# Edge network normalised in one PSUM bank, attention logits in PSUM, stores of turned-back rows from SyncE's queue

## The edit

The normalisation of a layer loses its batches: one product with the 128x128 matrix `bones` puts the variance sums, already spread, over the bank `pR` that the layer's own product lies in; ScalarE takes the logarithm out of it and writes the exponential back into it, 512 wide, and VectorE multiplies from there. The variance of layer c-1 and the product of layer c follow each other in step c. In the gat passes the turned sources alternate between two banks (the second is the one that the batches used), and VectorE writes the rectified logits over them, where they lay in SBUF. In all five passes the stores of turned-back rows are issued by SyncE, five steps behind its loads, instead of by ScalarE.

```diff
...
@@ mlp_product
-            need(pe, "mlp_kept", mlp_before(kind, it, m))
+            need(pe, "mlp_scaled", mlp_before(kind, it, m))
...
@@ mlp_keep
-            need(act, "mlp_variances", mlp_before(kind, it, m))
+            need(act, "mlp_rooted", mlp_before(kind, it, m))
...
@@ mlp_variance (batch_logs, batch_roots, batch_turn, batch_keep, mlp_spread removed)
-            for j in range(J):
-                last = pe.matmul(mv[:, column + 2 * j:column + 2 * j + 2], msq[:, T * j:T * j + T],
-                                 bones[:, 0:128:64], start=True, stop=True)
-            last.then_inc(sem("mlp_variances"), 1)
...
+            pe.matmul(mu[:, :], bones, msq[:, :], start=True, stop=True).then_inc(sem("mlp_variances"), 1)
+
+        def mlp_root(act, kind, it, m):
+            act.wait_ge(sem("mlp_variances"), mlp_done(kind, it, m))
+            act.activation(msq[:, :], mu[:, :], ACT.Ln, bias=epsc[:, :], scale=1.0 / D).then_inc(sem("mlp_logged"), 1)
+            act.wait_ge(sem("mlp_logged"), mlp_done(kind, it, m))
+            act.activation(mu[:, :], msq[:, :], ACT.Exp, scale=-0.5).then_inc(sem("mlp_rooted"), 1)
 
         def mlp_scale(dve, kind, it, m):
             u = ring[m % (2 * U)]
-            dve.wait_ge(sem("mlp_spread"), mlp_done(kind, it, m))
-            dve.tensor_tensor(u, u, mspread[:, :], ALU.mult).then_inc(sem("mlp_scaled"), 1)
+            dve.wait_ge(sem("mlp_rooted"), mlp_done(kind, it, m))
+            dve.tensor_tensor(u, u, mu[:, :], ALU.mult).then_inc(sem("mlp_scaled"), 1)
...
@@ mlp_step_act
             if mlp_here(it, c):
                 mlp_keep(act, kind, it, c)
             if c % U == 0 and c > 0:
-                batch_roots(act, kind, it, c // U - 1)
-            if c % U == 1 and c > 2 * U:
-                mlp_stores(act, kind, it, c // U - 2)
+                mlp_gelus(act, kind, it, c // U - 1)
+            if c % U == 1 and c > U:
+                mlp_stores(act, kind, it, c // U - 1)
...
@@ pass_sp
+            def store(it, c):
+                s = c % U
+                sp.wait_ge(sem("evacuated"), 2 * count(kind, it, c))
+                for h in range(2):
+                    sp.dma_start(to[h, ds(B * it + c, 1)].rearrange("a p j f -> p (a j) f"), O[s][:, h, :, :]) \
+                        .then_inc(sem(f"stored{s}"), 16)
...
+                if not (isinstance(it, int) and B * it + c < 5):
+                    store(it, c - 5)
                 if kind in COUNTED:
                     count_store(sp, kind, it, c, -9)
...
@@ pass_pe
+            banks_s = [pS, pV[2]] if gat else [pS, pS]
...
-                need(pe, "combined", n - 1)
-                turn(pS, s, 0, "logits_turned")
+                if gat:
+                    need(pe, "topped", n - 2)
+                else:
+                    need(pe, "combined", n - 1)
+                turn(banks_s[c % 2], s, 0, "logits_turned")
...
-                if gat and c % U == 2 and c > U:
-                    batch_turn(pe, kind, it, c // U - 1)
...
                 if c + 2 < G:
                     turn_targets(it, c + 2)
-                if gat:
-                    mlp_step_pe(pe, kind, it, c, 0)
+                if gat and mlp_here(it, c - 1):
+                    mlp_variance(pe, kind, it, c - 1)
+                if gat and mlp_here(it, c):
+                    mlp_product(pe, kind, it, c)
                 if not first:
                     turn_back(it, c - 1, 0)
-                if gat:
-                    mlp_step_pe(pe, kind, it, c, 1)
...
@@ pass_dve
+                turned = [pS, pV[2]][c % 2] if gat else pS
+                logit = turned if gat else pR
...
-                    dve.scalar_tensor_tensor(sl[:, :], sr[:, :], 0.2, sr[:, :], ALU.mult, ALU.max) \
+                    dve.scalar_tensor_tensor(logit[:, :], combined[:, :], 0.2, combined[:, :], ALU.mult, ALU.max) \
                         .then_inc(sem("logits"), 1)
...
                 dve.tensor_tensor(dl[:, :], logit[:, :], Nx[s][:, 0:W], ALU.subtract) \
                     .then_inc(sem("differences"), 1)
-                if gat:
-                    mlp_step_dve(dve, kind, it, c, 1)
+                if gat and mlp_here(it, c - 1):
+                    mlp_scale(dve, kind, it, c - 1)
...
@@ pass_act
                 act.activation(O[s][:, :, 2 * k:2 * k + 2, :],
                                pN[:, :].rearrange("p (j c f) -> p c j f", j=2, c=2), ACT.Copy) \
                     .then_inc(sem("evacuated"), 1)
-                if k == 1:
-                    act.wait_ge(sem("evacuated"), m)
-                    for h in range(2):
-                        act.dma_start(to[h, ds(B * it + c, 1)].rearrange("a p j f -> p (a j) f"), O[s][:, h, :, :]) \
-                            .then_inc(sem(f"stored{s}"), 16)
...
                     evacuate(it, c - 2, 1)
+                if gat and mlp_here(it, c - 1):
+                    mlp_root(act, kind, it, c - 1)
                 exponentiate(it, c)
...
```

More of the change, by code:

```diff
@@ L251, in build @@
         assert MG % U == 0 and len(LATE) == U and LAG >= 2 * U + 1
-        mu = mspread = pR
-        mv = pV[2][:, 0:U * K]
-        rootT = pV[2][0:U * K, 128:256]
+        mu = pR
         parts = lambda t: [t[:, :, :].rearrange("p t c -> p (t c)")[:, W * j:W * j + W] for j in range(3)]
@@ L260, in build @@
         mx = [early[0:7, W * j:W * j + W] for j in range(U)]
-        picks = early[0:U * K, U * W:U * W + 64 * U * K]
         msq = sb("msq", [128, W])
-        root = sb("root", [128, U * K])
-        roots = sb("roots", [U * K, 128])
         def mlp_here(it, m):
@@ L284, in mlp_lap @@
             return MG // U * order(kind) + it + b // U
-        def batch_before(kind, it, i):
-            return BATCHES * order(kind) + B // U * it + i
         def batch_layers(it, i):
             return LATE if i == BATCHES - 1 else [m for m in range(U * i, U * i + U) if mlp_here(it, m)]
-        def batch_columns(m):
-            return (BATCHES - 1, K * LATE.index(m)) if m in LATE else (m // U, K * (m % U))
         def mlp_load(sp, kind, it, c):
@@ L326, in mlp_keep @@
             act.wait_ge(sem("mlp_kept"), mlp_done(kind, it, m))
-            need(act, "mlp_variances", mlp_before(kind, it, m))
+            need(act, "mlp_rooted", mlp_before(kind, it, m))
             act.activation(msq[:, :], u, ACT.Square).then_inc(sem("mlp_squared"), 1)
         def mlp_variance(pe, kind, it, m):
-            i, column = batch_columns(m)
             pe.wait_ge(sem("mlp_squared"), mlp_done(kind, it, m))
-            need(pe, "mlp_logged", batch_before(kind, it, i))
-            need(pe, "mlp_roots_kept", batch_before(kind, it, i) - (m < G and m % U == 0))
@@ L402, in mlp_stores @@
                         .then_inc(sem(f"mlp_stored{b % U}"), 16)
-        def spread_at(it, c, place):
-            m = c - 5 if c % U == 2 and place == 0 else c - 4 if c % U == 2 or (c % U == 0 and place == 0) else -1
-            return m if mlp_here(it, m) else None
         def last_layer(it, m):
@@ L415, in last_layer @@
             return m
[L417 to L427, removed]
         def mlp_step_act(act, kind, it, c):
[L430 to L433, removed]
             if mlp_here(it, c):
@@ L436, in mlp_step_act @@
             if c % U == 0 and c > 0:
-                batch_roots(act, kind, it, c // U - 1)
-            if c % U == 1 and c > 2 * U:
-                mlp_stores(act, kind, it, c // U - 2)
[L441 to L447, removed]
+                mlp_gelus(act, kind, it, c // U - 1)
+            if c % U == 1 and c > U:
+                mlp_stores(act, kind, it, c // U - 1)
         def mlp_tail_pe(pe, kind):
-            full = G // U - 1
             mlp_variance(pe, kind, 0, G - 1)
[L453 to L457, removed]
             for m in LATE:
@@ L460, in mlp_tail_pe @@
                 mlp_variance(pe, kind, 0, m)
-            batch_turn(pe, kind, 0, full + 1)
-            for m in LATE:
-                mlp_spread(pe, kind, 0, m, LATE[-1])
         def mlp_tail_act(act, kind):
[L466 to L471, removed]
+            mlp_root(act, kind, 0, G - 1)
+            mlp_gelus(act, kind, 0, BATCHES - 2)
+            mlp_stores(act, kind, 0, BATCHES - 2)
             for m in LATE:
                 mlp_keep(act, kind, 0, m)
[L474 to L477, removed]
+                mlp_root(act, kind, 0, m)
+            mlp_gelus(act, kind, 0, BATCHES - 1)
+            mlp_stores(act, kind, 0, BATCHES - 1)
         def mlp_tail_dve(dve, kind):
[L480 to L485, removed]
+            for m in [G - 1] + LATE:
+                mlp_scale(dve, kind, 0, m)
             for q in range(U):
@@ L600, in load_indices @@
                     .then_inc(sem(f"indices{s}"), 16)
+            to = ends.rearrange("(c g j p) f -> c g p j f", c=2, g=G, j=J)
+            def store(it, c):
[4 more added lines that the diff above has]
+                        .then_inc(sem(f"stored{s}"), 16)
             for c in range(U):
```

(25 more changed lines are left out.)

## The computation

```
d = gelu(layer_norm(hood_coords @ Wd1 + bd1, g1, b1))
d = gelu(layer_norm(d @ Wd2 + bd2, g2, b2))
logits = w1[target] - w2[source] + d            # in pt
a = softmax of logits over the edges of a target
out = segment_sum(a * (w3[source] + d), target)
# gat: e = leaky_relu(alpha_s[src] + alpha_d[dst], 0.2), softmax over the edges of dst
```

## Where the time went without the edit

| | |
|---|---|
| time, median of 3 (lowest to highest) | 6803.6 us (6790.6 to 6818.5) |
| profiled execution: time; span | 6804.69 us; 6802.9 us |
| mean granted TensorE clock over the span | 0.801 |
| busy share: PE, PEld, DVE, ACT, POOL | 72%, 52%, 73%, 37%, 64% |
| granted clock, 200 to 1400 us (gat1) and 1600 to 2800 us (gat2) | 0.71, 0.71 |
| granted clock, 3000 to 3900 us (tc1), 4100 to 5000 us (tc2), 5300 to 6100 us (pt) | 0.96, 0.95, 0.81 |
| mean of one ScalarE pass of 128x512 (L897, L904, L914) | 630, 597, 594 ns |
| issues of stores from ScalarE's queue (ends<-rows) | 1020, two in a step |

### Profiler output for the unedited kernel

How to read it: one execution, slowest core, us unless ns; L and a number is a source line. 1 busy time by engine, 2 the same in 40 slices (tenths; PEclk the granted TensorE clock), 3 DMA queues, 4 the chain that set the end, 5 groups by cost and what they waited for, 6 DMA issues and landing times. The chain is left out here.

```text
span 6802.9 us, 102789 instructions
## 1 busy us (share of the span) xinstructions
PE 4887.0 (72%) x23586; PEld 3561.4 (52%) x23586; DVE 4978.1 (73%) x8422; ACT 2530.5 (37%) x4330; POOL 4325.7 (64%) x4380
## 2 busy tenths in 40 slices
PE   1788888846888888457777766777775677777488
PEld 1667676735766676334444433444443455445355
DVE  5777777746777777569998876998996599889711
ACT  0455555534555555323333322333332233333200
POOL 3776767637777766267777657777774677777500
PEclk9677777657767777579999878999997688888799
DMA  5655555525555555157776646676773577777666
GB/s 212 143 147 145 142 144 143 139 56 141 144 144 148 141 143 141 54 131 180 179 182 172 165 119 145 178 183 173 178 180 101 136 191 191 186 185 189 167 229 210
DMA packets 1543547, 1067.59 MB, mean 157 GB/s; under 512 B 746802, under 2 KB 1360184, under 8 KB 1543344
## 3 DMA queue, kind: packets, MB, share of 16 engines
q1 hardware_dynamic: 846236, 486.00, 26.4%
q0 software_dynamic: 140192, 282.81, 18.5%
q10 hardware_dynamic: 556916, 296.64, 14.7%
HBM read 686.65 MB, written 463.12 MB: 169 GB/s over the span
## 5 line engine op out<-in xcount | busy, mean ns | idle before, releaser
L651 POOL DMA_INDIRECT rows<-table,ix x4080 | 4036.7, 989 | 1519.2 <-issue 1229.6
L724 PE MATMUL ps<-cst,den 128*128 128x128 f32 x1224 | 385.8, 334 | 832.3 <-DVE num L876 739.7
L676 PEld LDWEIGHTS ps<-cst,rows 128*128 128x128 f32 x4896 | 671.9, 204 | 457.7 <-issue 457.7
L914 ACT ACTIVATE rows<-ps 128x512 f32<-128x512 f32 x1020 | 605.8, 594 | 819.5 <-PE ps L725 812.8
L897 ACT ACTIVATE arg<-dl 128x512 f32<-128x512 f32 x510 | 321.4, 630 | 1563.1 <-DVE dl L842 1111.1
L801 DVE TENSOR_TENSOR_SCAN ex<-fl,ex,ps 128x512 f32<-128x512 bf16 x510 | 646.4, 1267 | 228.5 <-PE ps L685 228.4
L724 PEld LDWEIGHTS ps<-cst,den 128*128 128x128 f32 x1224 | 197.2, 161 | 1046.8 <-issue 921.0
L676 PE MATMUL ps<-cst,rows 128*128 128x128 f32 x4896 | 741.1, 296 | 0.0
L721 PE MATMUL ps<-cst,den 128*128 128x128 f32 x1632 | 460.2, 376 | 343.9 <-ACT rows L914 209.7
L725 PE MATMUL ps<-cst,num 128*128 128x128 f32 x2040 | 655.5, 332 | 0.0
L876 DVE TENSOR_TENSOR_SCAN num<-ps,num,pv 128x512 f32<-128x512 f32 x510 | 648.9, 1272 | 0.0
(11 more groups left out here) (275 smaller groups left out, 9011.9 us busy)
## 6 DMA issues: line engine op xcount, KB each, us to landing
ends<-rows ACTq DMA_DIRECT2D x1020, 256.0 KB
fl<-flags SPq DMA_DIRECT2D x1020, 128.0 KB
xd<-spread SPq DMA_DIRECT2D x1020, 128.0 KB
counts<-M SPq DMA_DIRECT2D x610, 200.0 KB
rows<-table,ix POOLq DMA_INDIRECT x4080
TT<-counts SPq DMA_DIRECT2D x12, 3200.0 KB, 11.0
rows<-counts SPq DMA_DIRECT2D x12, 3200.0 KB, 11.3
spread<-arg SPq DMA_DIRECT2D x51, 512.0 KB, 10.6
```

The source lines that it names most:

```text
L651: pool.indirect_dma_start(out=Gt[s][:, j, h, :], out_offset=None, in_=table[:, :], in_offset=on_axis0(ix[s][:, k:k + 1])) \
L676: last = pe.matmul(cols, rows, ident, start=False, stop=(j == J - 1))
L724: pe.transpose(out[:, i, :, 1, :], part, ident)
L914: act.activation(O[s][:, :, 2 * k:2 * k + 2, :], pN[:, :].rearrange("p (j c f) -> p c j f", j=2, c=2), ACT.Copy) \
```

## A guess before measuring

TensorE was taken to bound most of a gat step, GpSimd's gathers at full clock and in tc and pt; about 1.0 us more in each of 204 gat steps, +205 us, gave 7010 us, range 6680 to 7260 us.

## On the chip

Slower: a run takes 2.2% more time than it did.

The changed kernel takes 6951.4 us (median of 4 runs, 6935.0 to 6988.1), the kernel before 6811.1 us in the same comparison: a ratio of 1.0218, 95% interval 1.0177 to 1.0259.

What follows compares the result with a forecast made beforehand.

Steps and rivals of the forecast that it cites:

- tc and pt steps are set by the gathers: In tc and pt, GpSimd's gathers set the step, so the moved stores were expected to change nothing.
- a gat step rises from 11.9 to 13.0 us: In the gat passes, serial normalisation adds about 1.0 us in each of 204 steps, +205 us.
- The sum: TensorE's gat step at full clock: 6.0 us of work plus waits of 2.3 and about 0.9 us, 9.2 us.
- 15.2 us at half clock: TensorE's need for a gat step at half clock: 12.0 us of work plus the new waits.
- the floor of 10.8 us from the gathers: GpSimd's gat step, (568 + 234)/67 us less its waits for indices, said to bind at full clock.
- the clock's mix: TensorE's share of time at full clock in the gat passes, taken as 42%, as before.
- the forecast's own formula: Gat step time from both clock shares: 1/(0.42/10.8 + 0.58/15.2) = 13.0 us.
- TensorE's stall behind the GELUs: In gat, a 3.4 us TensorE stall, after which the clock falls, stays and lengthens as the exponential waits too.
- The rival: In gat, less work keeps TensorE at full clock, steps fall to 10.8 us; about 6580 us; over 0.5% faster: chance 0.24.

Runs made afterwards that it cites:

- the slowest of all (7012.7 us): Changed kernel with the next step's source index list loaded ahead of the store of turned-back rows and the count stores in SyncE's step: 7012.7 us, ratio 1.0323.

## Afterwards

### Why the time came out near the forecast, for other reasons

Forecast were 7010 us and a loss; measured were 6951.4 us and a ratio of 1.0218. That the number came near was luck: the whole loss was put in the two attention passes (gat), where there is none, and none was put in tc1, tc2 and pt, where all of it is.

**Main cause.** The stores of turned-back rows stand in SyncE's queue ahead of the count stores, by which tc1, tc2 and pt write their finished edge counts to DRAM. The count stores are therefore issued 6.7 us after a step's first load instead of 4.7 (medians in tc1). VectorE waits for them before it may write the next counts: 149 us more in tc1, tc2 and pt together. In tc1 and tc2 the clock of TensorE is lower too (0.95 to 0.91, 0.97 to 0.91), and VectorE's wait for TensorE's product of the counts grows by 25 and 42 us; in pt it falls by 18. With the count stores issued first the clock is back at 0.98 and 0.96, so the late stores lower it; how was followed in one step only, where TensorE sat idle for 2.94 us behind a late store and its clock then fell. These passes are 193 us longer, the whole span 183.4. With the stores moved alone in the old kernel it took 6971.4 us, ratio 1.0255; with the one order turned round in the changed kernel, count stores first, 6752.0 us, ratio 0.9924.

**That tc and pt steps are set by the gathers, so that nothing was to be expected there from the moved stores: failed.** VectorE sets them: in tc1 before it worked for 945 of 1054 us, and its waits make up the rest. The queue that the stores went to was not looked at: a store that nobody waits for soon stood ahead of two with a close deadline. VectorE already waited 11, 7 and 29 us for the count stores in tc1, tc2 and pt before, which said that they had little slack.

**That a gat step rises from 11.9 to 13.0 us, +205 us: failed.** The sum put 6.0 us of TensorE work and 3.2 us of new waits in a step at full clock, but took GpSimd's 10.8 us there as the longer, and 15.2 us at half clock; with 42% of the time at full clock this gave 13.0. A step went to 11.75 us (11.8 before by the same measure, first to last numerator scan of the pass). The parts were near: TensorE's waits were estimated at 2.3 us (for the scaled layer) and 0.9 us (between the halves of the turning back) and measured 2.7 and 0.7 to 0.8; its work comes to 842/1200 x 0.75 x 11.75 = 6.2. Two terms were mis-sized. First, the floor of 10.8 us from the gathers: a gather fell from 1052 to 954 ns, which leaves (511 + 154)/67 = 9.9 us, and six steps of gat1 that ran at full clock throughout took 9.15 us each with TensorE busy 6.1, the 9.2 and 6.0 of the sum, so that GpSimd did not set them. Second, the clock's mix was held at 42% at full clock (a mean of 0.71) and rose to half (0.75); why was not tried. With these shares the forecast's own formula gives 1/(0.5/9.9 + 0.5/15.2) = 12.0 us, or 11.4 with 9.15 in place of 9.9, and the measured 11.75 lies between. The 15.2 us for a step at half clock was not measured by itself: no step of gat1 with the full set of products ran at half clock throughout. TensorE's stall behind the GELUs was to stay and lengthen. In 400 to 1200 us its longest wait at the turning back went from 3.4 to 0.8 us, and its longest wait for the scaled layer, 0.8 us before, is 5.1.

**What was left out: the gat passes gain from the moved stores too.** With the stores put back on ScalarE's queue and the rest of the change kept, a gat step takes 12.26 us, 0.44 more than before. So the rest, with the normalisation in series and shorter gathers, does cost, if less than half of what was forecast. Moving the stores takes 0.50 us a step off that. Part of it is that ScalarE's logarithm, for which VectorE and then TensorE wait, no longer stands behind its issuing: with the stores on ScalarE that wait was 25 us in 64 steps, and TensorE waited 0.55 us a step longer for the scaled layer. With the old normalisation the same move gains nothing there (+8 and +7 us). That ScalarE's time is worth something only once it is in the chain would fit, but is argued and not shown.

**The rival, that TensorE keeps its full clock and the time falls to 6580 us, did not come about:** the clock of gat1 rose from 0.71 to 0.75 only.

### What to carry to other kernels

When DMA issues are moved to another engine's queue, look at what stands behind them there and when each is needed: issue first what has a waiter, and put a store that nobody waits for soon at the end of the step. That the queue's engine has idle time does not make a pass safe; the wait rows of the buffers that this queue frees (here 11 us in tc1 before) say how much slack there is. And a total that agrees with a forecast proves nothing about its parts: compare the passes one by one.

### What the runs showed of the hardware

- In tc1, tc2 and pt it mattered little which queue issues the stores, and much what stands behind them: these passes took 3119 us together with the stores on ScalarE's queue, 3093 with them on SyncE's behind the count stores, and 3328 ahead of these. With all of the stores on SyncE's queue the kernel was the slowest of all (7012.7 us) or the fastest (6752.0 us), by order alone. The page "DMA: Bandwidth & Descriptors" of the Trainium skill, section "Issuing engines are not separate DMA queues", says that starting DMAs from several engines saves only the sequencer's time for issuing. These runs agree as far as they go; where that time stands decides what it is worth: 1.0 us of issuing a step ahead of the count stores, instead of behind them, came with 199 us of the kernel. In the gat passes the queue did matter: they took some 50 us less each with the stores off ScalarE.
- Two register loads of SyncE took 0.66 and 0.57 us at the median right behind the issuing of the stores (tc1 of the changed kernel), and 0.27 us each behind the issuing of loads (tc1 before).
- Gathers in the gat passes took 1052 ns on the mean before, 1054 with the stores moved alone, and 953 to 959 in the four kernels with the new normalisation and the logits in PSUM. In 400 to 1000 us 68 of 406 gathers took over 1.3 us before, and 6 of 402 after. The trace points to the logits. Three VectorE operations a step read them beside a second SBUF tensor. Before, with the logits in SBUF, the 204 gathers that overlap one of these three took 1147 ns on the mean, 65 of them over 1.3 us; the other 202 took 950 ns, 3 of them over. After, with the logits in PSUM, the 168 that overlap one of the three took 973 ns, 6 of them over. The page "SBUF — State Buffer" of the Trainium skill, section "SBUF: two separate sides", says that a VectorE operation with two SBUF inputs and a GpSimd operation that reads SBUF block one another on a shared port. The rule fits these overlaps, but no run here takes that part alone.
